# A four-layer graph network: building the count matrix from rows of 256 edges, with two ranges of source nodes in one PSUM column

**Trace summary.** The page is one execution under the profiler, slowest core; times in us unless marked ns, Lnnn a source line. Parts: engine busy times, 40 slices in busy tenths (PEclk is TensorE's granted clock), DMA queues, the critical chain, the costliest instruction groups (busy, mean ns, idle before and its releaser), DMA issues.

```text
span 539.2 us, 8979 instructions
## 1 busy us (share of the span) xinstructions
PE 428.5 (79%) x2119; PEld 307.2 (57%) x2120; DVE 384.4 (71%) x992; ACT 286.9 (53%) x754; POOL 230.9 (43%) x221
## 2 busy tenths in 40 slices
PE   4886876699958686797789798998989989969820
PEld 2433443366823332335578686886878868858620
DVE  3468866667669987546679798796997969954434
ACT  1277755631583561135567576685775757742310
POOL 4520000021084660006657677575775757736040
PEclk9989988899976697797999999898998989998985
DMA  7600000000000000035557577565675756720001
GB/s 174 187 2 1 0 0 0 1 1 1 0 2 0 1 2 0 17 102 167 146 157 198 167 201 202 156 205 158 197 210 150 205 171 182 211 79 0 2 1 47
DMA packets 20439, 49.91 MB, mean 93 GB/s; under 512 B 4403, under 2 KB 8653, under 8 KB 20414
## 3 DMA queue, kind: packets, MB, share of 16 engines
q0 software_dynamic: 13120, 42.49, 27.6%
q1 hardware_dynamic: 6120, 5.95, 4.1%
q10 hardware_dynamic: 1174, 1.16, 0.8%
HBM read 47.66 MB, written 1.93 MB: 92 GB/s over the span
## 4 chain that ended last, share of the span: by engine, by line
PE 63%; DVE 13%; issue 10%; ACT 6%; DMA 6%; POOL 1%; ACTq 0%; POOLq 0%; DVEq 0%
PE ps L973 58%; DVE q_sb L798 3%; DMA arena<-q_table,gidx 3%; DMA w_lr<-in_L_gnn_W_r 2%; ACT arena L438 2%; PE ps L1187 2%; DVE x L779 2%; ACT arena L448 1%; DVE stats L723 1%; POOL al_g L390 1%; DVE arena L882 1%; ACT xT L403 1%; PE ps L987 1%; ACT arena L403 1%; DMA al_table<-al_sb 1%
## 5 line engine op out<-in xcount | busy, mean ns | idle before, releaser
L361 POOL DMA_INDIRECT arena<-q_table,gidx x162 | 158.5, 979 | 118.4 <-DMA q_table<-q_sb 44.7
L882 DVE TENSOR_TENSOR arena<-arena,ps 128x512 f32<-128x512 f32 x162 | 110.6, 682 | 34.6 <-PE ps L973 29.6
L973 PE MATMUL ps<-whole,hot 128*128 128x256 f32 x324 | 109.3, 420 | 17.0 <-issue 17.0
L973 PE MATMUL ps<-parts,hotT 125*128 x324 | 105.9, 409 | 1.8 <-ACT hotT L403 1.0
L973 PE MATMUL ps<-rounded,hot 128*128 128x256 f32 x324 | 96.3, 379 | 1.9 <-DVE rounded L888 1.9
L553 ACT ACTIVATE whole<-arena 128x256 f32<-128x256 f32 x162 | 67.7, 418 | 39.3 <-DVE arena L882 31.8
L973 PE MATMUL ps<-arena 128*128 128x512 f16 (+1 forms) x334 | 57.0, 330 | 23.8 <-issue 21.3
L973 PEld LDWEIGHTS ps<-whole,hot 128*128 128x128 f32 x324 | 51.5, 200 | 34.5 <-issue 20.9
L973 PEld LDWEIGHTS ps<-rounded,hot 128*128 128x128 f32 x324 | 62.9, 196 | 12.9 <-issue 3.7
L888 DVE SCALAR_TENSOR_TENSOR rounded<-arena,rounded 128x256 fp32r<-128x256 f32 x162 | 68.1, 420 | 0.5 <-ACT rounded L556 0.5
L556 ACT ACTIVATE rounded<-arena 128x256 fp32r<-128x256 f32 x162 | 66.3, 409 | 0.0
(11 more groups left out here) (182 smaller groups left out, 566.2 us busy)
## 6 DMA issues: line engine op xcount, KB each, us to landing
arena<-q_table,gidx POOLq DMA_INDIRECT x162, 3.7
q_table<-q_sb SPq DMA_DIRECT2D x5, 250.0 KB
w_sb<-in_L_gnn_W SPq DMA_DIRECT2D x1, 1024.0 KB, 13.8
x<-in_x ACTq DMA_DIRECT2D x1, 625.0 KB
out<-x SPq DMA_DIRECT2D x5, 125.0 KB
w_sb<-in_L_gnn_W SPq DMA_DIRECT2D x1, 512.0 KB, 12.3
arena<-in_dst SPq DMA_DIRECT2D x1, 312.5 KB
w_lr<-in_L_gnn_W_l ACTq DMA_DIRECT2D x1, 256.0 KB, 7.1
```

Of the source, the lines that this page charges most:

```text
L361: pool.indirect_dma_start(ring[:, k, :], None, q_dram[:, :], bass.IndirectOffsetOnAxis(ap=gidx[:, k:k + 1], axis=0)).then_inc(gathered[k], 16)
L882: V.tensor_tensor(ring[:, k, :], ring[:, k, :], ps[:, 5 + k % 2, :], ALU.add).then_inc(summed[k], 1)
L973: return nc.tensor.matmul(o, a, b, start=start, stop=stop, skip_group_check=True)
```

**Timings so far.**

| | us |
|---|---|
| time before, median of 3 (lowest to highest) | 541.85 (540.12 to 544.18) |
| profiled execution, its own time | 540.92 |
| its span in the trace | 539.2 |
| PE busy | 428.5 (79%) |
| DVE busy | 384.4 (71%) |
| ACT busy | 286.9 (53%) |
| GpSimd (POOL) busy | 230.9 (43%) |
| mean granted clock of PE | 0.904 of full speed |

**Task.**

```python
# layer 0: mean over the incoming edges
sums = segment_sum(x[src], dst, 625)
counts = segment_sum(ones(E), dst, 625)
out = sums / maximum(counts, 1) @ W_l.T + x @ W_r.T + b_r
# layer 1: graph attention, 4 heads, over all edges and self loops,
#          softmax over the incoming edges of a node, then layernorm and relu
# layer 2: edge convolution
feat = concatenate([x[dst], x[src] - x[dst]], -1)
msg = relu(feat @ W1 + b1) @ W2 + b2
out = segment_sum(msg, dst, 625) / (counts + 1e-8)
# layer 3: attention over heads of the first 625 edges
```

**Patch.** Rows become 256 edges long, so that 79 rows and the borders fit in 84 places of the list. Each place stands for two items, the even and the odd edges of the row, with the same node tile; the list of items, which layer 2 also walks, is 168 long in place of 162, 28 turns of six in place of 27. PE takes the node tile of a place from words that hold eight of them, by shift and mask, and the loop over rounds is written out. In the count matrix source nodes 0 to 374 and 375 to 624 share the columns 0 to 374: the one-hot has a weight of 1 or of 2048, and the two counts are taken apart when the matrix is copied out. The fourth linear product of layer 0 and the fifth move, the transposes go by destination tile, and a test that the edges are sorted and that no destination has too many edges joins the count of list places; a general path is taken otherwise.

```diff
-ET = 128
+ET = 256
 TILES = -(-E // ET)
 TAIL = E - (TILES - 1) * ET
-LOW_TILES = TILES - 128
 U = 6
 TOGETHER = 4
 HALF = U // 2
 GROUP = 6
 GROUPS = 3
-WIDE = GROUP * GROUPS
-DVE_HOTS = 2
-FAST_WIDE = -(-(TILES + NT - 1) // WIDE)
-FAST_ITEMS = FAST_WIDE * WIDE
+FAST_GROUPS = -(-(TILES + NT - 1) // GROUP)
+FAST_TWOS = FAST_GROUPS * GROUP
+FAST_ITEMS = 2 * FAST_TWOS
 FAST_TURNS = FAST_ITEMS // U
-ALL_WIDE = -(-(TILES * NT) // WIDE)
-ALL_ITEMS = ALL_WIDE * WIDE
+ALL_GROUPS = -(-(TILES * NT) // GROUP)
+ALL_TWOS = ALL_GROUPS * GROUP
+ALL_ITEMS = 2 * ALL_TWOS
 ALL_TURNS = ALL_ITEMS // U
-REST_CHUNK = (ALL_ITEMS - FAST_ITEMS) // 2
+REST_CHUNK = (ALL_TWOS - FAST_TWOS) // 2
...
+LOWER = 3 * NP
+UPPER = 2 * NP
+HEAVY = 2048
+FAR = 8
...
+            load_edges(dst_i, dst, 0, True, dst_loaded)
+            load_edges(src_i, src, 0, False, src_loaded)
+            load_edges(dst_next, dst, 1, False, shifted_loaded)
+            load_edges(dst_far, dst, FAR * ET, False, shifted_loaded)
...
-            def hots(g, first=False):
-                for j in range(GROUPS):
-                    if not first:
-                        act.wait_ge(hots_used[j], g - 1)
-                    for k in range(GROUP * j + DVE_HOTS, GROUP * (j + 1)):
-                        last = nc.scalar.activation(apart[:, k, :], iota16[:, 0:128], ACT.Abs, bias=t_dst[:, wide_item(g, k)],
-                                                    scale=-1.0)
-                    last.then_inc(apart_done[j], 1)
-                    if j:
-                        near(g, j - 1)
-                near(g, GROUPS - 1)
-
-            def near(g, j):
-                act.wait_ge(apart_done[j], g)
-                group = slice(GROUP * j + DVE_HOTS, GROUP * (j + 1))
-                nc.scalar.activation(hot_dst[:, group, :], apart[:, group, :], ACT.Relu, bias=ones[:, 0:1],
+            def hots(g, j, before, aparts):
+                if before is not None:
+                    act.wait_ge(hots_used[j], before)
+                for k in range(GROUP):
+                    last = nc.scalar.activation(apart[:, j, k, :], iota16[:, 0:128], ACT.Abs, bias=t_dst[:, two_item(g, k, 1)],
+                                                scale=-1.0)
+                last.then_inc(apart_done, 1)
+                act.wait_ge(apart_done, aparts)
+                nc.scalar.activation(hot_dst[:, j, 1, :, :], apart[:, j, :, :], ACT.Relu, bias=ones[:, 0:1],
                                      scale=-1.0).then_inc(dst_built[j], 1)
...
+            with act.If(n <= FAST_TWOS):
+                for g in range(1, FAST_GROUPS + 1):
+                    use, j = divmod(g - 1, GROUPS)
+                    hots(g, j, use or None, g)
+                    if g < 3:
+                        linear_out(NT - 3 + g)
...
+                    nc.scalar.activation(adj[0:NP, b, LOWER:N], ps[0:NP, b, 0:UPPER], ACT.Relu, bias=below[0:NP, :],
+                                         scale=1.0 / HEAVY).then_inc(adj_copied_a, 1)
+                    copy(adj[0:NP, b, 0:LOWER], ps[0:NP, b, 0:LOWER]).then_inc(adj_copied_a, 1)
...
+            dve.wait_ge(shifted_loaded, 96)
+            step(V.tensor_tensor(against[:, 0:ET], dst_f[:, :], dst_next, ALU.is_gt))
+            step(V.tensor_tensor(against[:, ET:2 * ET], dst_f[:, :], dst_far, ALU.is_equal))
+            settle()
+            step(V.tensor_reduce(odd[:, :], against[:, :], AX.X, ALU.add))
+            settle()
+            V.scalar_tensor_tensor(entries[:, :], odd[:, :], float(ALL_TWOS), has_sum[:, NT - 1:NT], ALU.mult,
+                                   ALU.add).then_inc(entries_ready, 1)
...
+            read_list(0, FAST_TWOS, list_read)
+            dve.wait_ge(list_read, 2)
+            fast_src = t_src[:, 0:FAST_ITEMS]
+            step(V.tensor_scalar(t_upper[:, :], fast_src, float(LOWER), None, ALU.is_ge))
+            V.tensor_copy(t_dst16[:, :], twos(t_dst[:, 0:FAST_ITEMS], 0))
+            step(V.tensor_tensor(shifted[:, :, :], by_word, eighths[:, :].unsqueeze(1).to_broadcast([1, WORDS, IN_WORD]), ALU.mult))
+            settle()
+            step(V.scalar_tensor_tensor(t_column[:, :], t_upper[:, :], -float(LOWER), fast_src, ALU.mult, ALU.add))
+            step(V.tensor_scalar(t_weight[:, :], t_upper[:, :], float(HEAVY - 1), 1.0, ALU.mult, ALU.add))
+            step(V.tensor_reduce(words_f[:, :], shifted[:, :, :], AX.X, ALU.add))
+            settle()
+            V.tensor_copy(words[:, :], words_f[:, :]).then_inc(list_read, 1)
...
+            def hots(g, j, before):
+                if before is not None:
+                    dve.wait_ge(hots_used[j], before)
+                column = slice(GROUP * (g - 1), GROUP * g)
+                V.tensor_tensor(hot_dst[:, j, 0, :, :], iota16[:, 0:128].unsqueeze(1).to_broadcast([128, GROUP, 128]),
+                                t_dst16[:, column].unsqueeze(2).to_broadcast([128, GROUP, 128]), ALU.is_equal)
+                for k in range(GROUP):
+                    for r in range(2):
+                        at = two_item(g, k, r)
+                        last = V.tensor_scalar(hot_src[:, j, k, r, :], iota16[:, 0:LOWER], t_column[:, at], t_weight[:, at],
+                                               ALU.is_equal, ALU.mult)
+                last.then_inc(src_built[j], 1)
...
+            with dve.If(n <= FAST_TWOS):
+                for g in range(1, FAST_GROUPS + 1):
+                    use, j = divmod(g - 1, GROUPS)
+                    hots(g, j, use or None)
+                for b in range(NT):
+                    upper, lower = adj[0:NP, b, LOWER:N], adj[0:NP, b, 0:UPPER]
+                    dve.wait_ge(adj_copied_a, 2 * b + 1)
+                    step(V.tensor_scalar(upper, upper, ROUND, ROUND, ALU.add, ALU.subtract))
+                    dve.wait_ge(adj_copied_a, 2 * b + 2)
+                    settle()
+                    V.scalar_tensor_tensor(lower, upper, -float(HEAVY), lower, ALU.mult, ALU.add).then_inc(adj_copied_v, 1)
...
-                    for k in range(GROUP * j, GROUP * (j + 1)):
-                        if k < GROUP * j + DVE_HOTS:
-                            V.tensor_scalar(hot_dst[:, k, :], iota16[:, 0:128], t_dst[:, wide_item(g, k)], None, ALU.is_equal)
-                        last = V.tensor_scalar(hot_src[:, k, :], iota16[:, 0:NW], t_src[:, wide_item(g, k)], None, ALU.is_equal)
-                    last.then_inc(src_built[j], 1)
...
             def make_list(w, sem_in, base, done):
-                pe.wait_ge(sem_in, base)
-                for q in range(2 * NT):
-                    b, kt = q // 2, q % 2
-                    one = pick[:, q, 0:w]
-                    mm(ps[:, 0, 0:w], src16[:, kt, :], one, q == 0, q == 2 * NT - 1)
-                    mm(ps[:, 1, 0:w], dst_loc[:, b, kt * ET:(kt + 1) * ET], one, q == 0, q == 2 * NT - 1)
-                    last = mm(ps[0:1, 2, 0:w], tile_no[:, b:b + 1], one, q == 0, q == 2 * NT - 1)
+                for b in range(NT):
+                    pe.wait_ge(sem_in, base + b + 1)
+                    one = pick[:, b, 0:w]
+                    for r in range(2):
+                        mm(ps[:, r, 0:w], twos(src16[:, :], r), one, b == 0, b == NT - 1)
+                        mm(ps[:, 2 + r, 0:w], twos(dst_loc[:, b, :], r), one, b == 0, b == NT - 1)
+                    last = mm(ps[0:1, 5, 0:w], tile_no[:, b:b + 1], one, b == 0, b == NT - 1)
...
-            def adjacency(g):
-                tiles = tiles_at(WIDE * g + (PAD - WIDE), WIDE)
-                for j in range(GROUPS):
-                    pe.wait_ge(src_built[j], g)
-                    pe.wait_ge(dst_built[j], g)
-                    for k in range(GROUP * j, GROUP * (j + 1)):
-                        mm(ps[:, bass.ds(tiles[k], 1), :], hot_dst[:, k, :], hot_src[:, k, 0:512], False, True)
-                        last = mm(flat[:, bass.ds(tiles[k] * 128 + 2560, 128)], hot_dst[:, k, :], hot_src[:, k, 512:NW],
-                                  False, True)
+            def last_linear():
+                pe.wait_ge(lin_read, 4)
+                linear(NT - 1)
+
+            with pe.If(n_items <= FAST_TWOS):
+                pe.wait_ge(lin_read, 2)
+                for b in range(NT):
+                    mm(ps[:, b, 0:LOWER], zeros[:, 0:128], zeros[:, 0:LOWER], True, True)
+                _, held = nc.values_load_multi_w_load_instructions(
+                    words[0:1, :], engines=[mybir.EngineType.PE], min_val=0, max_val=(1 << 24) - 1,
+                    skip_runtime_bounds_check_because="eight node tiles' numbers of three bits each")
+
+                def tile_of(two):
+
+                    number = (held[two // IN_WORD] >> (3 * (two % IN_WORD))) & 7
+                    return number.with_bounds(min_val=0, max_val=NT - 1)
+
+                for g in range(1, FAST_GROUPS + 1):
+                    use, j = divmod(g - 1, GROUPS)
+                    pe.wait_ge(src_built[j], use + 1)
+                    pe.wait_ge(dst_built[j], use + 1)
```

(249 more changed lines are left out.)

100 lines of the change are left out of this document (51 added, 49 removed).

**Predicted.** The prediction took PE's loads and products to bound the matrix stage before, VectorE after. Its terms, -17 + 1 + 8.5 = -7.5 us, gave about 534 us; it predicted 533.5 us, between 523 and 549.

**Effect.** Slower: a run takes 5.6% more time than it did.

| | before | after |
|---|---|---|
| time, median of 10 runs (us) | 543.02 (538.77 to 546.46) | 572.94 (570.68 to 576.07) |
| span of the profiled execution (us) | 539.2 | 570.1 |
| mean granted clock of PE | 0.904 | 0.858 |

The ratio is 1.0559, with a 95% interval of 1.0516 to 1.0602: the change makes the kernel slower by about 30 us. The forecast was 533.5 us.

The account below looks back on a forecast made before the run.

Parts of the forecast that it names:

- 17 us less for building the count matrix: Count-matrix stage: last product ends near 94 us instead of 111.6, 17 us earlier.
- 1 us more for taking the counts apart: Copying out the count matrix: separating the two counts costs some 1 us more than the plain copies.
- 8.5 us more for layer 2: Loop of layer 2: 1.41 us for each item, list grows by six items, so plus 8.5 us.
- the 4.4 us pause: Matrix stage before the change: PE's load of 18 node tile numbers holds the chain 4.4 us every second round.
- VectorE would set the pace: Matrix stage: PE stops being the limit; VectorE needs 4.4 us for each of 14 groups, 61 us.
- 0.29 us for a compare of 375 columns: Matrix stage on VectorE: two-scalar half-precision compare estimated between measured rows; 12 take 3.5 us.
- 0.9 us for the destination hots of six places: Matrix stage on VectorE: 768 elements of a two-input operation, scaled from 1.49 us for 1280.
- feared slow form: Matrix-stage compares: odd length and starts give 0.45 us each, stage 88 us, kernel near 561 us; slower by over 1%: 0.19.
- this stage end 16 us earlier, net: Matrix stage: products end 17 us earlier, less 1 us for taking the counts apart.
- near 30: Matrix stage: VectorE begins near 30 us, about 1.5 us later than before, as the list is read in more steps.
- forecast gain of 7.5 us: Whole kernel: -17 + 1 + 8.5 = -7.5 us, to about 534 us; faster by over 1% at 0.60.

**Why the prediction was wrong.**

**The main cause, which the prediction did not have.** The time comes from PE's loads of node tile numbers into registers in the loop of layer 2. A load of 27 numbers took 2.35 us before and 6.38 us after, and the chain of waits stands still for it once in each of six iterations: 6 x 4.03 = 24 us. The cause is the start address of the load. The list grew from 27 to 28 turns of six items; with four turns to an iteration the loop now begins a turn later, 72 bytes into the list in place of 48, and its steps of 96 bytes keep it off every multiple of 16. Moving the list by 8 bytes in the changed kernel brought the load back to 2.35 us and the time from 572.9 to 545.5 us; the same move in the kernel before raised the load to 6.39 us and the time from 542.9 to 572.4 us. So the cause is shown in both directions. Why a load is slower from such an address, no run shows.

**The step that failed.** The prediction added up 17 us less for building the count matrix, 1 us more for taking the counts apart, and 8.5 us more for layer 2. For the last term it took the loop of layer 2 at an unchanged price, 1.41 us an item, times six more items. In the traces the stretch from the first to the last load of tile numbers in layer 2 grew by 38.2 us. The added turn, which stands ahead of the loop, is 7.9 of it, as forecast; the six iterations are the other 30.3. What failed is the assumption that a loop whose body is unchanged keeps its price: its start in the list had changed. The kernel before held the sign. The same load of 18 numbers took 4.28 and 1.6 us in turn, since rounds of 72 bytes alternate between the two kinds of start. The prediction quoted the 4.4 us pause, noticed that it came every second round, and did not ask why.

**Why the slowdown is more than the loads.** Between the changed kernel and the same kernel with the list moved, the six iterations differ by 27.1 us (234.6 and 207.5). The loads are 24.2 of it, and PE's products are most of the rest: it was busy with the same products for 195.3 and 192.6 us. The granted clock fell with it. These are the 4 us behind a pause, first in the kernel before and then in the kernel after (columns: stretch, length, busy us and instructions of PE, PE's weight loads, DVE, ACT and POOL, granted clock, DMA share, GB/s):

```profile
370.84:374.84 4.00, 4.00 (x15) 3.28 (x15) 1.25 (x3) 1.00 (x3) 1.10 (x2) 0.62 0.63 186
```

```profile
388.41:392.41 4.00, 4.00 (x12) 3.34 (x13) 1.07 (x2) 1.00 (x3) 0.00 (x0) 0.50 0.00 0
```

After PE stood idle for 6.5 us the granted clock was 0.50 to 0.59 in such a window, 0.50 being the lower of its two levels, 1.2 of 2.4 GHz. After 2.5 us of idling in the kernel before it was 0.62 in four such windows and 1.00 in one. Over 100 us of the loop it was 0.90 in place of 0.95. The kernel before took 204.3 us for its six iterations, 3.2 us less than the changed kernel with the list moved; its first two ran at a clock of 1.00 in the traced execution.

**The matrix stage: right in kind, its gain overrated.** The prediction said that VectorE would set the pace, with 0.29 us for a compare of 375 columns and 0.9 us for the destination hots of six places; measured were 0.288 and 0.86. The hit on 0.29 is partly luck: it was taken between a row of 640 half-precision columns with one scalar, 0.49 ns a column, and one of 256 float32 columns with two, 1.33 ns a column, which leaves all from 0.18 to 0.50 us open, and these rows differ in more than the number of scalars. The feared slow form of an odd length of 375 did not appear. The prediction had this stage end 16 us earlier, net; the first product with the matrix came 9.3 us earlier.

The mis-sized term is mainly the start: VectorE began the hots at 34.96 us and not near 30, and it lost 2.6 us more in the fourth group of compares. With GpSimd's two additions cut to a thirty-second, the hots began at 31.90 us, no group was long, the matrix was ready 5.6 us earlier and the time was 566.9 us in place of 572.9. So VectorE stood still while GpSimd added. The Trainium skill, page "SBUF — State Buffer", section "Who interferes with whom", says that a VectorE operation in a mode that uses both ports and a GpSimd operation lock each other out of a shared pair of ports for a whole instruction; this trace agrees, with a cast that took 2.91 us beside an addition of 2.92, though it does not show the mode. The kernel before had this sign too: its first compare of 128 columns, at 28.53 us, took 1.22 us in place of 0.25 and ended at 29.75, as a GpSimd addition of 2.91 us ended at 29.70. Another 3 us of the late start is in the chain as a weight of layer 3 that GpSimd could use at 25.2 us in place of 21.9; six more transfers of edges are issued ahead of it. That these six cause it was read from the traces and not tested. Taking the counts apart and transposing cost 7.2 us from the first copy to the first product, 5.6 before; the forecast was 1 us more.

**What the change is worth without the loads.** With the list moved by 8 bytes the changed kernel stands at 1.0026 (0.9985 to 1.0066) of the kernel before, no measurable difference, so the forecast gain of 7.5 us is not there either. In the trace its first product with the matrix came 8.4 us earlier, and layer 2, from its first to its last load, took 12.3 us longer: what the matrix stage gains, the longer list and the clock take back.

**The strongest other side.** The prediction named a slow form of the compares, with 561 us, as the way to a loss. The time did end on that side, from another cause.

**What to carry to other kernels.**

A change in how long a list is can move where an untouched loop starts in it. When a chain shows a pause that comes every second round, look at the duration of the one instruction in it and at its address before you extend the pattern. In these kernels loads of values into registers were worth an aligned start, a multiple of 16 bytes from the start of the list, and a stride that keeps it. And a gain in one stage has to be read against every stage that walks the same list.

**What the runs showed of the hardware.**

- A load of numbers from SBUF into PE's registers took 0.85, 1.6 and 2.35 us for 9, 18 and 27 numbers of four bytes where it began at a multiple of 16 bytes from the start of the list's buffer (offsets 0, 32, 48, 80 and others), 0.083 us for each further number; and 2.18, 4.28 and 6.38 us where it began 4, 8 or 12 bytes beside one, 0.233 us for each further number. Only 9 numbers were seen 4 bytes beside one. Loads of one kind differed by 0.06 us at most, whatever else the runs varied. The buffer's own address is not on record. The Trainium skill, page "SBUF — State Buffer", section "Specifications (TRN2)", says that SBUF has lines of 16 bytes and that crossing to a new line costs a penalty; it does not speak of register loads, and no run here shows that these lines are the reason.
- One load of 11 words from another buffer took 1.36 us, 0.12 us a number, between the two rates.
- A compare and multiply with two scalars, 375 half-precision columns at starts 750 bytes apart, took 0.288 us in a row, against 0.31 us for 640 columns with one scalar.
- A VectorE cast of 84 columns took 2.91 us beside a GpSimd addition of 2.92 us and 0.26 us with that addition cut to 0.27 us; a compare of 375 columns took 2.93 us beside an addition of 3.04 us, where its median was 0.36 us in the same trace.
